# TensorE's wait at a batch's two barriers, placed after two projections or two transpositions

## The edit

At both barriers TensorE still drains and signals at the same place (`arrive`), and waits for the others later. At the first one it waits ahead of the third step that takes a bank of `FB`, so that the projections of q and k of the first chunk and group come before the wait; ahead of its signal it now waits for VectorE's last read of a `place` bank of the batch before (`u_dve`). At the second barrier it waits ahead of the third transposition `turn`, so that two of them come before the wait. The other four engines are unchanged: they signal and wait as before.

```diff
--- before.py
+++ after.py
@@ -644,10 +644,14 @@
             eng.wait_ge(sem, value if sem in (scat, *xg_in) else ONE + value)
             eng.sem_inc(passed, 1)
 
-        def meet(eng, n):
+        def arrive(eng):
 
             eng.sem_inc(passed, 1)
             eng.drain().then_inc(phase, 1)
+
+        def meet(eng, n):
+
+            arrive(eng)
             wait_apart(eng, phase, ENGINES * n)
 
         block = ctx.enter_context(nc.Block())
@@ -1263,7 +1267,8 @@
 
             lead_turns(0)
             for b in batches(pe):
-                meet(pe, 2 * b + 1)
+                pe.wait_ge(u_dve, ONE + NCH * b)
+                arrive(pe)
 
                 def rows_out(j, t):
                     if j == 0 and t == 0:
@@ -1293,6 +1298,8 @@
                         s1 = S1[n1 % NS1]
                         n1 += 1
                     if kind in ("turn", "proj", "vproj"):
+                        if n0 == 2:
+                            wait_apart(pe, phase, ENGINES * (2 * b + 1))
                         if n0 >= NFB:
                             use = FIRST[n0 - NFB]
                             if use[0] == "vproj":
@@ -1387,11 +1394,13 @@
                         mm(O[j % 2][3 * HD:P, firsts[1]:CH], onesv[:, :], Sm[:, at % NSM, firsts[1]:CH], start=begins, stop=r == LAST_ROUND[j]).then_inc(pv_done, 1)
                     elif kind == "out":
                         rows_out(*step[1:])
-                meet(pe, 2 * b + 2)
+                arrive(pe)
                 n = 0
                 for step in ROUTING:
                     kind, j = step[:2]
                     ci = NCH * b + j
+                    if n == 2 and kind == "turn":
+                        wait_apart(pe, phase, ENGINES * (2 * b + 2))
                     if kind in ("turn", "back", "old", "place"):
 
                         if n >= 2:
```

## The computation

```python
    x = L0_attn_x
    mod = (_silu(L0_c) @ L0_wmod).reshape(L0_c.shape[0], 6, 1, -1)
    sa, ca, ga, sb, cb, gb = (mod[:, 0], mod[:, 1], mod[:, 2], mod[:, 3], mod[:, 4], mod[:, 5])
...
    h = _layernorm(x, axis=-1) * (1 + ca) + sa
    x = x + ga * _L0_attn_ref(h, L0_attn_Wqkv, L0_attn_bqkv, L0_attn_Wo, L0_attn_bo)
    h = _layernorm(x, axis=-1) * (1 + cb) + sb
    x = x + gb * _L0_ffn_ref(h, L0_ffn_gate_weight, L0_ffn_gate_up_proj, L0_ffn_down_proj, L0_ffn_old_to_new)
    return x
```

## Baseline

| what | value |
| --- | --- |
| time before, median of 3 runs | 4149.68 us (4140.92 to 4151.5) |
| the profiled execution's own time | 4141.9 us |
| its span in the profile | 4140.1 us |
| TensorE (PE) busy | 3813.8 us, 92% |
| TensorE's weight loads (PEld) busy | 2324.4 us, 56% |
| VectorE (DVE) busy | 2750.3 us, 66% |
| GpSimd (POOL) busy | 2789.4 us, 67% |
| ScalarE (ACT) busy | 1803.7 us, 44% |
| mean granted TensorE clock | 0.961 of full speed |

### One profiled run, no edit

One profiled execution on the slowest core, in us unless ns is written; L12 is line 12 of the kernel. 1 busy time (PEld: TensorE's weight loads), 2 busy tenths in 40 slices (PEclk: granted clock), 3 DMA queues, 4 the chain that ended last, 5 costly groups with the idle time before them and its releaser, 6 DMA issues. The chain is left out here.

```text
span 4140.1 us, 81206 instructions
## 1 busy us (share of the span) xinstructions
PE 3813.8 (92%) x21344; PEld 2324.4 (56%) x21344; DVE 2750.3 (66%) x5889; ACT 1803.7 (44%) x3526; POOL 2789.4 (67%) x2299
## 2 busy tenths in 40 slices
PE   5999999987999999879999999879999999869998
PEld 2755555456755555457655554467545554547776
DVE  3777677466767767476776775567677674646665
ACT  1345555423355555333456555233455654311111
POOL 3778788824688879716788888427788898125554
PEclk8999999988999999989999999989999999879999
DMA  6543344342533343424533343424433343269997
GB/s 208 176 145 91 93 104 109 91 181 96 181 105 100 90 114 96 159 95 153 165 79 99 102 109 106 175 80 171 133 94 82 99 109 109 82 164 259 258 257 187
DMA packets 305135, 549.12 MB, mean 133 GB/s; under 512 B 59572, under 2 KB 99636, under 8 KB 301492
## 3 DMA queue, kind: packets, MB, share of 16 engines
q1 hardware_dynamic: 283192, 485.62, 39.2%
q0 software_dynamic: 21504, 58.40, 6.0%
HBM read 311.86 MB, written 174.85 MB: 118 GB/s over the span
## 5 line engine op out<-in xcount | busy, mean ns | idle before, releaser
L1166 ACT ACTIVATE Pt<-PS 128x512 f32<-128x512 f32 (+3 forms) x2560 | 1203.6, 543 | 940.9 <-PE PS L1359 500.1
L1030 POOL TENSOR_TENSOR Sm<-Pt 128x512 f32<-128x512 f32 (+3 forms) x960 | 1035.4, 1084 | 302.2 <-ACT Pt L1166 278.7
L1678 DVE TENSOR_REDUCE part<-PS 128x1 f32<-128x512 f32 x1536 | 997.4, 684 | 290.1 <-PE PS L1336 286.0
L1336 PE MATMUL PS<-QK 96*128 96x512 f32 (+3 forms) x2560 | 1008.2, 413 | 53.1 <-DVE part L1674 27.4
L1359 PE MATMUL PS<-QK 97*128 97x512 f32 (+3 forms) x2560 | 978.4, 403 | 11.7 <-ACT Pt L1166 3.8
L1383 PE MATMUL PS<-Pt,V 128*32 128x512 f32 (+3 forms) x5120 | 861.8, 550 | 17.1 <-POOL Sm L1030 16.9
L1387 PE MATMUL PS<-Sm,onesv 128*32 128x512 f32 (+3 forms) x1920 | 810.6, 530 | 0.0
L1030 POOL TENSOR_TENSOR Sm<-Sm,Pt 128x512 f32<-128x512 f32 (+1 forms) x640 | 713.5, 1115 | 50.2
L1359 PEld LDWEIGHTS PS<-QK 97*128 97x128 f32 x2560 | 478.5, 190 | 447.4 <-issue 303.5
L1674 DVE CUSTOM_DVE_ANT_0 PS<-PS,consts 128x128 f32<-128x128 f32 (+3 forms) x1024 | 501.7, 495 | 279.2 <-PE PS L1336 276.4
L1336 PEld LDWEIGHTS PS<-QK 96*128 96x128 f32 x2560 | 489.8, 193 | 240.3 <-DVE part L1678 115.0
(11 more groups left out here) (169 smaller groups left out, 5112.2 us busy)
## 6 DMA issues: line engine op xcount, KB each, us to landing
QK<-qkd SPq DMA_DIRECT2D x720, 128.0 KB, 3.1
qkd<-st SPq DMA_DIRECT2D x64, 1024.0 KB, 4.5
Wg<-wgu SPq DMA_DIRECT2D x48, 768.0 KB, 5.0
o<-od SPq DMA_DIRECT2D x448, 64.0 KB, 2.0
W<-wd SPq DMA_DIRECT2D x3, 6144.0 KB, 21.2
Wd<-wdn SPq DMA_DIRECT2D x48, 384.0 KB, 5.8
xin<-x SPq DMA_DIRECT2D x16, 1024.0 KB, 7.7
vd<-vst SPq DMA_DIRECT2D x16, 1024.0 KB, 6.2
```

What stands on the lines that cost most here:

```text
L1030: nc.gpsimd.tensor_tensor(total, of[0][:, first:CH] if i == 1 else total, of[i][:, first:CH], ALU.add).then_inc(sum_done, 1)
L1166: nc.scalar.activation(Pt[:, t % NPT, first:CH], S2[t % NS2][:, first:CH], ACT.Exp, scale=SCALE).then_inc(exp_done, 1)
L1336: mm(s1[:, 0:w], QK[0:3 * HD, hh % 2, 0, qb * P:(qb + 1) * P], QK[0:3 * HD, hh % 2, 1, c * CH:c * CH + w], start=True, stop=True).then_inc ...
L1678: v.reduce_max(part[:, qb, cc:cc + 1], s1[:, 0:w], AX.X).then_inc(s1_dve, 1)
```

## Timing with the edit

New time over old: 0.9975, so close to no change.

| kernel | time, median (lowest to highest) | ratio to the kernel before, 95% interval |
| --- | --- | --- |
| before | 4143.22 us (4138.25 to 4151.5) | |
| after | 4136.36 us (4128.99 to 4141.64) | 0.9975 (0.9968 to 0.9982) |

A forecast was written before the change was run, and what follows sets the result against it. The barriers were taken to cost TensorE little, 24.8 us idle of 4149.68 us (0.6%), TensorE being over 95% busy behind the first. Savings 6.9 + 2.8 = 9.7 us, less 0.7 us absorbed, gave 4140.7 us, range 4131 to 4150.

The forecast's parts named there:

- 2.2 us of each first barrier: First barrier, three batches: only VectorE's 1.75 us sum and about 0.5 us of signalling are saved, as TensorE must jump too.
- a jump that is cheap or hidden: First barrier: if TensorE's loop jump costs little, all but 1 us of each wait is saved, time near 4134 us.
- as forecast (0.3 us): Very first barrier: TensorE still needs GpSimd's last piece of the input and gains about 0.3 us.
- this should stay: Behind the first barrier: the 6.9 us saved is kept, as TensorE is over 95% busy through projections and scores.
- 0.7 us in all for what is absorbed: Taken off the 9.7 us sum of both barriers for what later waits absorb.
- the way to no gain: First projections: other engines or transfers set the pace, the head start melts, added wait and moved transfers cost a little: 4152 us.
- 2.8 us forecast: Second barrier: two transpositions done beforehand let ScalarE's first copy start at the barrier's opening, 0.7 us per batch, 2.8 us together.
- local part: Second barrier: ScalarE's first copy can start when the barrier opens, 0.7 us saved per batch.
- It is passed on: Routing behind the second barrier: a chain through ScalarE, so the 0.7 us per batch reaches the kernel's time, 2.8 us.

## Review

### Why the prediction was right in its result, and where its steps missed

The forecast was 4140.7 us, 9.0 us under the time then known for the kernel before. Measured are 4136.4 us, a gain of 10.4 us (7.5 to 13.3; 6.9 us by the medians); in a second comparison, on another chip, it was 5.0 us (0.8 to 9.1; 5.5 us by the medians). The main cause of the gain is the first barrier of a batch: TensorE stands idle there for 2 us or less instead of 5.5 us, and its clock does not fall in eight openings of nine. With that wait alone moved, the kernel was 6.6 us faster (ratio 0.9984, 0.9975 to 0.9993), as much as with both (0.9988, 0.9978 to 0.9998, on the same chip). The opening of a batch, from TensorE's last routing product of the batch before to its third projection step, went from 13.4, 13.4 and 9.9 us in the second to fourth batch to 7.4, 7.6 and 6.2 us in a second trace of the changed kernel. The kernel times alone do not tell the barriers apart, as the second wait moved alone gave 4.1 us (0.4 to 7.9); the traces do: the openings are 13 to 16 us shorter, the routings behind the second barrier no shorter. That the sum of the forecast came out near was in part luck: its saving at the first barrier was put too low, without the clock, and what is lost again behind it too low as well.

**The step that was too small: 2.2 us of each first barrier.** The forecast held that the second part of the wait is VectorE's jump to the loop's next turn, that TensorE must make the same jump itself, and that it so saves only VectorE's sum and 0.5 us of signalling. (It gave 3.45 us from the sum's end to TensorE's start. That is about where the barrier opens, 3.4 us after the sum; TensorE's start at 977.44 is 3.69 us after it.) TensorE went on 1.4 to 2.0 us after its last product in the loop, where it had waited 5.4 to 5.6 us, and 0.25 us after it in the last batch (2.5 us before). That is 3.6 to 4.1 us and 2.2 us saved: a jump of TensorE's own shows, but it costs 1.4 to 2.0 us at most. The forecast had named this case, a jump that is cheap or hidden, with a time near 4134 us: the idle time did come back so, but the kernel's time did not follow in full. The first batch gained little, as forecast (0.3 us), because TensorE needs GpSimd's last piece of the input there: its opening was between 0.5 us shorter and 0.4 us longer.

**The term that was missing: TensorE's clock.** In the kernel before, the opening of a batch in the loop ran at a mean granted clock of 0.75 of full speed (0.83 in the last batch): the clock had fallen to the lower level, 1.2 GHz, in the idle time of 5.4 to 5.6 us, and the first projections ran at it. With the moved wait (the second to fourth batch in three traces) it was 0.82 in one of nine openings and 0.97 to 1.00 in the other eight, all or nearly all at the upper level, 2.4 GHz. The second batch's opening, projections (up to TensorE's product 500 of the batch) and transition to the scores (up to product 800), the kernel before, in us: the stretch, its length, the busy times of PE, PEld, DVE, ACT and POOL, the granted clock, the DMA share and GB/s:

```profile
971.60:985.00 13.40, 7.85 (x27) 6.11 (x26) 3.30 (x2) 0.69 (x1) 1.96 (x2) 0.75 0.32 102
985.00:1094.10 109.10, 104.39 (x478) 84.89 (x478) 80.91 (x123) 41.87 (x58) 83.49 (x38) 1.00 0.47 161
1094.10:1160.60 66.50, 62.40 (x301) 43.30 (x299) 49.95 (x96) 26.54 (x48) 46.69 (x29) 1.00 0.52 176
```

The second trace of the changed kernel, second batch:

```profile
971.20:978.50 7.30, 5.86 (x26) 4.61 (x25) 3.14 (x2) 0.69 (x1) 1.67 (x1) 0.99 0.09 11
978.50:1089.10 110.60, 105.85 (x477) 86.04 (x477) 80.74 (x124) 41.92 (x58) 83.70 (x40) 0.98 0.50 170
1089.10:1159.40 70.30, 67.72 (x302) 45.99 (x300) 50.52 (x96) 27.03 (x48) 46.60 (x29) 0.90 0.49 166
```

The first of the last three numbers, 0.75 against 0.99 in the opening, is the granted clock. With the barrier where it was and its wait filled with eight products thrown away, the projections started no earlier (5.34 us after the routing in the third batch, 5.36 before) and took 5.6 us instead of 7.7, and the kernel was 3.7 us faster (ratio 0.9991, 0.9982 to 1.0; 6.6 us by the medians). So 2.0 to 2.2 us a batch in the loop are the clock's, 1.6 us in the last one. The Trainium skill, "TensorE: Matmul & The Clock Gate", section "What's actually happening", has the same two levels, the lower one for an idle and the upper one for a busy engine; by that rule, the traces of the openings agree.

This kernel saves no work, and its time cannot be told from those of the moved waits (6.6 us with the first alone, 5.0 us with both). In the second and third batch its openings gave 4.5 us, and all of it was left where the attention is under way (4.7 us); with the wait moved they gave about 11 us and 3.7 us were left (means of three traces). How much of the measured gain is the head start's, and not the clock's, is not shown.

**The step that failed: "this should stay".** The forecast took TensorE, over 95% busy (in the rows above 96% in the projections and 94% in the transition), to set the pace from here on, and took off 0.7 us in all for what is absorbed. The openings of the second to fourth batch gained 13.4 to 15.8 us together in three traces (two of the changed kernel, one with the first wait alone moved), of which 6.5 us (mean of the three) were left where the attention is under way. Two things took the rest.

First, the transfers and the other engines start when the barrier opens, which is no earlier than before: 5.1 to 5.3 us after the last routing product in the loop. In the changed kernel's second batch TensorE reaches the next chunk's transpositions ahead of the chain that must free a bank, and waits longer for VectorE, after which its clock is at the lower level again (granted 0.50 from 1002.0 to 1005.4). The product behind the transpositions, before and then in the second trace of the changed kernel:

```profile
1007.03 0.74 PE L1320 MATMUL PS<-hTu,W 128*128 128x512 f32 x2 [0.78 <-DVE vst L1647]
```

```profile
1002.09 1.22 PE L1327 MATMUL PS<-hTu,W 128*128 128x512 f32 x2 [1.84 <-DVE vst L1656]
```

1.06 us are the longer wait, 0.48 us the first two products' slower pace. With some 7 us of VectorE's work put ahead of the barrier in both kernels, this stretch (the projections) was 3.1 to 5.0 us longer in the changed one, and the changed one was about 15 us faster where its openings were 22.8 us shorter. The forecast had named this as the way to no gain (other engines set the pace and the head start melts); it is real, but takes only a part.

Second, the transition to the scores ran at a granted clock of 0.90 and took 70.3 us in the rows above; before it ran at 1.00 and took 66.5 us, a wait for the scores included. In the rows above the slow part is one piece, behind 42.6 us at clock 1.00 with TensorE busy for 41.0 us:

```profile
1089.10:1131.70 42.60, 41.02 (x176) 31.60 (x174) 32.53 (x52) 11.72 (x18) 27.18 (x12) 1.00 0.53 184
1131.70:1145.40 13.70, 13.07 (x49) 6.55 (x49) 7.74 (x18) 6.37 (x12) 8.58 (x7) 0.50 0.65 226
```

In the second and third batch the transition took 66.4 to 66.6 us in all eight passes of the four kernels whose first wait stands where it was (the kernel before, the second wait moved alone, the wait filled, VectorE's work added), and 67.5 to 70.3 us in all six passes of the three traces with it moved and no work added. That goes with the moved wait, but not as a rule: with the wait moved and that work of VectorE ahead of the barrier it was 66.5 and 66.6 us, and in the first batch, where nothing is gained ahead of it, it took 70.4 us in the kernel before with VectorE's extra work, and 66.5 us in the kernel with only the second wait moved, with the same work up to there:

```profile
199.10:269.50 70.40, 67.82 (x302) 45.97 (x300) 50.51 (x97) 26.98 (x48) 46.62 (x29) 0.90 0.49 166
```

```profile
200.00:266.60 66.60, 63.75 (x302) 43.84 (x301) 50.10 (x97) 26.71 (x48) 46.77 (x29) 0.97 0.51 175
```

What makes the clock fall there is open. Such stretches may be why executions of one kernel differ by 10 us and more, but no run shows it.

**The second barrier: 2.8 us forecast.** Its local part was nearly right: ScalarE's first copy started 2.0 us after TensorE's last product with the output weights and not 2.6, and the products of the first logits 1.2 us earlier in the first batch (0.7 in the last). "It is passed on" did not hold beside the moved first wait: the routings of the first three batches took 130.1 to 131.3 us in two traces of the changed kernel, 130.4 to 130.5 before, and the kernel with both waits moved was not seen to be faster than the one with the first alone. With the second wait alone moved they took 129.6 to 130.1 us and the kernel was 4.1 us faster (ratio 0.999, 0.9981 to 0.9999), so the 2.8 us may be right for that change alone; the interval hardly tells it from nothing, and not from twice as much.

One place where the head start goes is seen in the last batch, VectorE's first operations on the logits, before and then in the second trace of the changed kernel:

```profile
3532.39 1.28 POOL L948 TENSOR_TENSOR xc<-xc,rows 128x512 f32<-128x512 f32 x1
...
3533.25 0.69 DVE L1707 TENSOR_TENSOR key<-PS,negb 128x512 f32<-128x512 f32 x1 [5.91 <-PE PS L1422]
...
3534.70 0.69 DVE L1710 TENSOR_TENSOR key<-key,lmx 128x512 f32<-128x512 f32 x1
```

```profile
3525.57 3.71 POOL L952 TENSOR_TENSOR xc<-xc,rows 128x512 f32<-128x512 f32 x3
...
3526.60 0.69 DVE L1716 TENSOR_TENSOR key<-PS,negb 128x512 f32<-128x512 f32 x1 [3.63 <-PE PS L1431]
...
3528.04 1.78 DVE L1719 TENSOR_TENSOR key<-key,lmx 128x512 f32<-128x512 f32 x1
```

VectorE had the logits 2.3 us sooner, counted from TensorE's last output product, but GpSimd's additions, which hang on the barrier and a load, had not moved with them: the subtraction that had run behind them now ran beside them and took 1.78 us instead of 0.69. The Trainium skill, "SBUF — State Buffer", section "SBUF: two separate sides", says that GpSimd and a VectorE operation with two SBUF inputs lock a shared port pair, and the later one blocks. The rows agree: the subtraction has two SBUF inputs, starts while GpSimd is at work and ends 0.54 us after GpSimd's last addition, at 3529.28. Its 1.1 us more take back a part of the 2.3 us.

### What to carry to other kernels

A barrier's wait can stand behind all work whose inputs and outputs the other engines have let go; what it gives at that place is the engine's idle time and, where the pause had let the clock fall, the slow products behind it, here 2 us on top of 3.6. Count as kept only what the next stretch cannot take back (here 6.5 of 13 to 16 us were kept): look for the first transfer or engine whose start hangs on the barrier itself, and move that too. Before a loop's jump is charged to a barrier, compare the same place in an unrolled pass.

### What the runs showed of the hardware

VectorE's last work and the barrier's opening were 3.2 to 3.5 us apart in the loop and 0.5 us in the unrolled batch. With eight more operations behind the sum, 7.1 us of work, the gap was 0.2 us in the loop and in the unrolled batch: the barrier opened only 3.8 to 4.0 us later in the loop, but 6.8 us later in the unrolled batch. This fits a way to the loop's next turn that the sequencer makes while its engine still has work in hand, and that shows only where it must first wait for the last operation's end, as it does for the sum. What the sequencer does in that time was not measured.

Filling a 5.4 us pause of TensorE with 2.1 us of useless products made the kernel faster by 3.7 us (0 to 7.5), in reach of the 6.6 us (2.9 to 10.4) with the first wait moved, where the pause holds useful products.
